# Expert loop written out for all 64 experts, second hidden part padded to 128 rows, eight output slots instead of four

### What does this kernel compute?

```python
logits = xf @ gate_w.T
scores = jax.nn.softmax(logits, axis=-1)
gate_vals, idx = jax.lax.top_k(scores, TOPK)           # TOPK = 6, E = 64
...
buf = jnp.full((E, CAPACITY), N, dtype=jnp.int32)      # CAPACITY = 128
buf = buf.at[fe, pos].set(ft.astype(jnp.int32), mode='drop')
xe = xpad[buf]                                          # (64, 128, 256)
h = silu(einsum('ecd,eid->eci', xe, w1)) * einsum('ecd,eid->eci', xe, w3)   # 176 hidden
ye = einsum('eci,edi->ecd', h, w2)
...
routed = (op * gate_vals.reshape(-1)[:, None]).reshape(N, TOPK, D).sum(axis=1)
z = silu(xf @ sw1.T) * (xf @ sw3.T) @ sw2.T
return (routed + z).reshape(Bb, Tt, D)
```

### What does the change do?

All eight blocks of experts are written out, so that every index is a constant; gather and scatter take their column of the slot table directly, and the copies to `src` and `dest` with their waits are gone, as are the counters (`sem_inc` on `pool_held`, `sp_held`) behind groups of waits. The second hidden part is padded from 48 to 128 columns: `he` and the second weight tile `wb_sb` get zeros there, written once by two memsets on VectorE near the start, so that its transpose gives 128 rows, ScalarE evicts both parts in one operation, and the second down matmul contracts over 128 rows. The output slots go from four to eight (`YE_R`).

```diff
-YE_R = 4
+YE_R = 8
...
-        wb_sb = sb("wb_sb", [FR, WR, L])
-        src = sb("src", [P, BLK], I32)
-        dest = sb("dest", [P, BLK], I32)
+        wb_sb = sb("wb_sb", [P, WR, L])
...
-        he = sb("he", [P, 2, FI])
+        he = sb("he", [P, 2, 2 * P])
...
-        ye = prod[:, :, :, :].rearrange("p r a c -> p r (a c)")[:, :, 0:L]
+        ye = prod[:, :, :, :].rearrange("p r a c -> p (r a c)").rearrange("p (s d) -> p s d", d=L)
...
-                sp.dma_start(wb_sb[:, r, :], wb[e, :, :]).then_inc(wb_in[j], 16)
-
+                sp.dma_start(wb_sb[0:FR, r, :], wb[e, :, :]).then_inc(wb_in[j], 16)
+
+            sp.wait_ge(s_wb_zero, 1)
...
-            with sp.Fori(2, E // BLK) as b:
+            for b in range(2, E // BLK):
                 for j in range(BLK):
                     sp.wait_ge(e_down, (b - 2) * BLK + j + 1)
-                    sp.sem_inc(sp_held, 1)
                     load_weights(b, j)
...
                 e, s = b * BLK + j, j % XR
-                pool.wait_ge(src_ready, e + 1)
                 if later(e, XR):
                     pool.wait_ge(xe_tr, e - XR + 1)
                     pool.wait_ge(gate_ready, e - XR + 1)
-                pool.sem_inc(pool_held, 1)
                 pool.indirect_dma_start(
                     out=xe[:, s, :], out_offset=None, in_=xf_dram,
-                    in_offset=bass.IndirectOffsetOnAxis(ap=src[:, j:j + 1], axis=0),
+                    in_offset=bass.IndirectOffsetOnAxis(ap=slot_token[:, e:e + 1], axis=0),
...
-                pool.sem_inc(pool_held, 1)
                 pool.indirect_dma_start(
                     out=acc_dram[i],
-                    out_offset=bass.IndirectOffsetOnAxis(ap=dest[:, j:j + 1], axis=0),
+                    out_offset=bass.IndirectOffsetOnAxis(ap=slot_token[:, e:e + 1], axis=0),
...
+            pool.wait_ge(table_step, 5)
             for j in range(FETCH):
                 fetch(0, j)
-            experts(0)
-            with pool.Fori(1, E // BLK - 1) as b:
+            for b in range(E // BLK):
                 experts(b)
-            experts(E // BLK - 1)
...
             dve.tensor_tensor(dtap, anti[:, :].unsqueeze(1).to_broadcast([P, H, P]),
                               dsk[:, :].unsqueeze(2).to_broadcast([P, H, P]), ALU.mult).then_inc(s_dmul, 1)
+            dve.memset(wb_sb[:, :, :], 0.0).then_inc(s_wb_zero, 1)
+            dve.memset(he[:, :, FI:2 * P], 0.0).then_inc(s_he_zero, 1)
             dve.wait_ge(s_dmul, 1)
...
                 if later(e, BLK):
-                    dve.wait_ge(added[j % 2], 16 * (b * (BLK // 2) + j // 2 - BLK // 2 + 1))
                     dve.wait_ge(ye_ready, e - BLK + 1)
-                dve.sem_inc(held, 1)
-                dve.tensor_copy(dest[:, j:j + 1], slot_token[:, bass.ds(e, 1)]).then_inc(dest_ready, 1)
...
-                    if not (last and j + FETCH >= BLK):
-                        index(*shift(b, j, FETCH))
...
-                act.activation(heT[:, j % 2, 0, :], HT[j % 2][:, 0:P], ACT.Copy)
-                act.activation(heT[0:FR, j % 2, 1, :], HT[j % 2][0:FR, P:2 * P], ACT.Copy).then_inc(heT_ready, 1)
+                act.activation(heT[:, j % 2, :, :].rearrange("p k c -> p (k c)"), HT[j % 2][:, 0:2 * P], ACT.Copy
+                               ).then_inc(heT_ready, 1)
...
-                pe.transpose(HT[j % 2][0:FR, P:2 * P], he[:, j % 2, P:FI], ident[:, :]).then_inc(he_tr, 1)
+                pe.transpose(HT[j % 2][:, P:2 * P], he[:, j % 2, P:2 * P], ident[:, :]).then_inc(he_tr, 1)
...
-                pe.matmul(YE[j % 2][:, 0:L], lhsT=heT[0:FR, j % 2, 1, :], rhs=wb_sb[:, r, :],
+                pe.matmul(YE[j % 2][:, 0:L], lhsT=heT[:, j % 2, 1, :], rhs=wb_sb[:, r, :],
                           start=False, stop=True).then_inc(e_down, 1)
```

More of the change, by code:

```diff
@@ L175, in build @@
         w_in = [sem(f"w_in{i}") for i in range(BLK)]
+        s_wb_zero, s_he_zero = sem("wb_rest_zeroed"), sem("he_rest_zeroed")
         wb_in = [sem(f"wb_in{i}") for i in range(BLK)]
@@ L194, in build @@
         stored = [sem(f"stored{j}") for j in range(GB)]
-        held, pool_held, sp_held = sem("waits_held"), sem("pool_waits_held"), sem("sp_waits_held")
+        held = sem("waits_held")
         onehot_ready, us_ready, zs_ready, th_ready = [sem(n) for n in (
@@ L204, in build @@
             "e_down_done", "ye_ready")]
-        eq_done, gate_ready, src_ready, dest_ready = [sem(n) for n in (
-            "eq_done", "gate_ready", "src_ready", "dest_ready")]
+        eq_done, gate_ready = sem("eq_done"), sem("gate_ready")
         added = [sem(f"added{i}") for i in range(2)]
@@ L760, in gates @@
                 dve.tensor_tensor(eq[:, j % 2, :], xe[:, s, EXP:EXP + TOPK],
-                                  iota_e[:, bass.ds(e, 1)].to_broadcast([P, TOPK]), ALU.is_equal
+                                  iota_e[:, e:e + 1].to_broadcast([P, TOPK]), ALU.is_equal
                                   ).then_inc(eq_done, 1)
@@ L772, in hidden @@
                     dve.wait_ge(he_tr, e - 1)
-                dve.tensor_tensor(he[:, j % 2, :], ge[:, j % 2, :], HH[j % 2][:, FI:2 * FI], ALU.mult
+                dve.tensor_tensor(he[:, j % 2, 0:FI], ge[:, j % 2, :], HH[j % 2][:, FI:2 * FI], ALU.mult
                                   ).then_inc(he_ready, 1)
@@ L808, in _ @@
             dve.wait_ge(table_step, 5)
-            def index(b, j):
-                dve.tensor_copy(src[:, j:j + 1], slot_token[:, bass.ds(b * BLK + j, 1)]).then_inc(src_ready, 1)
-            dve.tensor_copy(src[:, 0:FETCH], slot_token[:, 0:FETCH]).then_inc(src_ready, FETCH)
             for t in range(LEFT + 2, B):
@@ L818, in _ @@
             hidden(0, 0)
-            experts(0)
-            with dve.Fori(1, E // BLK - 1) as b:
+            for b in range(E // BLK):
                 experts(b)
-            experts(E // BLK - 1)
             gated(E // BLK - 1, BLK - 1)
@@ L1003, in _ @@
             silu(0, 0)
-            experts(0)
-            with act.Fori(1, E // BLK - 1) as b:
+            for b in range(E // BLK):
                 experts(b)
-            experts(E // BLK - 1)
         @block.tensor
@@ L1285, in _ @@
             pe.wait_ge(late_added, B - LEFT)
-            experts(0)
-            with pe.Fori(1, E // BLK - 1) as b:
+            pe.wait_ge(s_he_zero, 1)
+            pe.wait_ge(s_wb_zero, 1)
+            for b in range(E // BLK):
                 experts(b)
-            experts(E // BLK - 1)
             down(E // BLK - 1, BLK - 1)
```

### What did one profiled run look like?

The page is one execution under the profiler, slowest core; times in us unless marked ns, Lnnn a source line. Parts: engine busy times, 40 slices in busy tenths (PEclk is TensorE's granted clock), DMA queues, the critical chain, the costliest instruction groups (busy, mean ns, idle before and its releaser), DMA issues. The chain is left out here.

```text
span 448.2 us, 8537 instructions
## 1 busy us (share of the span) xinstructions
PE 368.5 (82%) x1872; PEld 258.0 (58%) x1872; DVE 281.9 (63%) x1017; ACT 137.8 (31%) x452; POOL 312.0 (70%) x392
## 2 busy tenths in 40 slices
PE   0869599889979968988999989888999989999200
PEld 0768497778868846667656544454554545655100
DVE  5799988999998999996444334344343343433144
ACT  2143013325423443753333322322323323323000
POOL 7989699499759833133678678878878788887510
PEclk9989979989998999999999999999999999999755
DMA  7999930000000000001599999999999998545589
GB/s 277 391 385 353 336 112 12 15 14 14 12 15 12 15 13 26 26 26 39 131 254 272 256 247 231 242 253 239 235 244 245 245 246 191 84 86 74 59 233 341
DMA packets 42318, 72.86 MB, mean 163 GB/s; under 512 B 4912, under 2 KB 31024, under 8 KB 42160
## 3 DMA queue, kind: packets, MB, share of 16 engines
q1 hardware_dynamic: 30000, 55.21, 36.5%
q0 software_dynamic: 12288, 17.31, 22.4%
HBM read 55.19 MB, written 17.31 MB: 162 GB/s over the span
## 5 line engine op out<-in xcount | busy, mean ns | idle before, releaser
L482 POOL DMA_INDIRECT routed_sum<-prod,dest x64 | 101.5, 1586 | 32.1 <-issue 12.9
L1239 PE MATMUL bank<-w_sb,xn 128*128 (+1 forms) x256 | 92.5, 484 | 0.3 <-ACT xn L974 0.3
L468 POOL DMA_INDIRECT qT<-token_rows,src x64 | 68.0, 1062 | 25.6 <-issue 19.5
L782 DVE TENSOR_SCALAR prod<-bank,gate 128x256 f32<-128x256 f32 x64 | 31.0, 484 | 82.3 <-PE bank L1260 55.7
L372 POOL TENSOR_TENSOR kv<-kT 128x256 f32<-128x256 f32 (+1 forms) x128 | 67.7, 559 | 1.6 <-PE bank L1036 1.6
L1239 PEld LDWEIGHTS bank<-w_sb,xn 128*128 128x128 f32 x256 | 43.4, 189 | 34.5 <-issue 20.2
L982 ACT ACTIVATE ge<-bank 128x176 f32<-128x176 f32 x64 | 20.3, 318 | 122.5 <-PE bank L1239 122.5
L536 DVE TENSOR_TENSOR prod<-bank,qT 128x128 f32<-128x128 f32 (+1 forms) x192 | 51.3, 321 | 3.1 <-PE bank L1036 2.5
L1034 PE MATMUL bank<-kv,T 128*128 128x192 f32 x128 | 36.4, 369 | 16.3 <-DVE prod L536 15.4
L1260 PE MATMUL bank<-wb_sb,xn 48*128 (+1 forms) x128 | 44.5, 428 | 0.0
L773 DVE TENSOR_TENSOR he<-ge,bank 128x176 f32<-128x176 f32 x64 | 21.6, 338 | 36.3 <-ACT ge L982 35.8
(11 more groups left out here) (121 smaller groups left out, 666.8 us busy)
## 6 DMA issues: line engine op xcount, KB each, us to landing
w_sb<-in_wa SPq DMA_DIRECT2D x64, 480.0 KB, 5.2
routed_sum<-blank SPq DMA_DIRECT2D x2, 2176.0 KB, 19.8
wb_sb<-in_wb SPq DMA_DIRECT2D x64, 48.0 KB, 4.9
token_rows<-rows SPq DMA_DIRECT2D x16, 136.0 KB, 1.7
T<-in_taps SPq DMA_DIRECT2D x4, 512.0 KB, 7.8
T<-routed_sum SPq DMA_DIRECT2D x4, 512.0 KB, 5.0
kT<-routed_sum SPq DMA_DIRECT2D x4, 512.0 KB, 5.6
out<-kT SPq DMA_DIRECT2D x4, 512.0 KB, 4.2
```

Source lines behind the costliest of these rows:

```text
L468: pool.indirect_dma_start(out=xe[:, s, :], out_offset=None, in_=xf_dram, in_offset=bass.IndirectOffsetOnAxis(ap=src[:, j:j + 1], axis=0), ...
L482: pool.indirect_dma_start(out=acc_dram[i], out_offset=bass.IndirectOffsetOnAxis(ap=dest[:, j:j + 1], axis=0), in_=ye[:, j % YE_R, :], in_o ...
L1239: last = pe.matmul(HH[j % 2][:, 0:2 * FI], lhsT=xeT[:, j % 2, k, :], rhs=w_sb[:, r, k * 2 * FI:(k + 1) * 2 * FI], start=k == 0, stop=k == 1)
```

### How fast was the old version?

| | before |
|---|---|
| time, median of 3 runs (lowest to highest) | 451.11 us (450.63 to 451.48) |
| profiled execution: its own time, its span | 449.98 us, 448.2 us |
| instructions | 8537 |
| busy share of the span: PE / DVE / ACT / POOL | 82% / 63% / 31% / 70% |
| mean bandwidth of the DMA engines | 163 GB/s, 72.86 MB |
| software DMA queue (gathers and scatters) | 12288 packets, 17.31 MB |
| granted TensorE clock, mean of the span | 0.945 |

### What did the forecast say?

The prediction took GpSimd to bound the expert stage. From 451.1 us it took 4 us for stalls, added 1 us for the memset and took about half a microsecond for the counter: 447.5 us, range 440 to 454.

### Faster or slower?

New time over old: 1.0054, so slower.

| | before | after |
|---|---|---|
| median, 13 runs each (lowest to highest) | 449.74 us (448.09 to 451.61) | 453.64 us (450.17 to 455.00) |
| ratio | | 1.0054, 95% interval 1.0035 to 1.0074 |
| profiled execution: its own time, its span | 449.98 us, 448.2 us | 450.17 us, 448.4 us |
| instructions | 8537 | 7046 |
| busy share PE / DVE / ACT / POOL | 82 / 63 / 31 / 70% | 77 / 60 / 30 / 69% |

The changed kernel is slower by about half a per cent. The medians alone are 0.87% apart, which lies outside the interval of the ratio; both say slower, and the text goes by the ratio. An execution more than 1.5% above the fastest of its kernel is left out of a ratio. The profiled execution of the changed kernel is the fastest of its 13, so its trace shows the mechanism and little of the loss.

What follows compares the result with a forecast made beforehand.

Steps and rivals of the forecast that it cites:

- GpSimd sets the pace: Expert stage, 230 to 410 us: GpSimd's scatters, gathers and the idle time before them fill all of the 180 us.
- The gap does not shrink with the loop gone: GpSimd in the expert stage: its gap of about 0.30 us should not shorten when the loop is written out.
- the half microsecond allowed for the counter: GpSimd's gaps: about half a microsecond less, for the chance that removing the counter shortens them.
- TensorE's idle time before the 48-row load goes: Expert stage: padding should remove TensorE's 18.6 us idle before the 48-row weight load, most becoming waiting for GpSimd.
- A faster TensorE and eight slots should give most of it back: -4 us: GpSimd's stalls before scatters: a faster TensorE and eight slots instead of four win back most of 4.4 us, -4 us.
- the 4.4 us of stalls: GpSimd's idle time before scatters above its floor, 21.1 - 54 x 0.31 us, taken as what can be won.
- The memset, +1 us: VectorE near the start: the new memset of 4096 elements per partition, part of it hidden, costs +1 us.
- the half of 7.7 us: Estimated duration of the new memset on VectorE near the start; 7.7 us was the most it would take.
- the row that served as a bound: Profile row, 484 ns for 256 elements, from which the memset was put at 7.7 us at most.
- The other side as it was written, 455 us with stalls that come from DMA traffic and remain: Strongest slower case: memset whole in the start-up chain, stalls remain, 451.1 + 4 = 455 us; slower overall 0.26.

### Why was the prediction wrong?

The prediction was 447.5 us, faster by about 0.8%; measured were 453.64 us against 449.74 us, slower by 0.54% (0.35 to 0.74%; the medians alone are 0.87% apart).

The main cause of the missing gain is that GpSimd's stalls in the expert stage are waits for the landing (the last semaphore mark) of the scatter two experts before, into the same sum, and the change takes none of these waits away. With four sums in place of two for the first 48 experts, so that a scatter waits for the one four before it, the idle time ahead of the scatters fell to 0.306 us each, the gap that stands there in any case, although the scatters landed no sooner (5.6 and 5.8 us after their start, median). The time fell to 443.88 us in the changed kernel and to 443.06 us in a kernel with the experts written out but no padding and four slots, ratios of 0.9866 and 0.9850 to the kernel before. Adding the two extra sums to the output is not in these times.

**GpSimd sets the pace: right.** Its scatters and gathers with their gaps fill the 180 us between 230 and 410 us before and after alike (85.7 + 21.9 + 57.4 + 16.4 us = 181.4 us after, with those that cross the window's edges).

**The gap does not shrink with the loop gone: right; the half microsecond allowed for the counter did not come.** The gap is 0.30 us before each gather after the change as well.

**TensorE's idle time before the 48-row load goes: right, and worth nothing.** It fell from 18.6 to 2.9 us in the window, and the wait for gathers before weight loads rose from 23.1 to 57.0 us. The price of the 48 rows was twice what the prediction counted: the kernel before had about 0.33 us (18.6 us over 56 experts) ahead of each pair of 48-row loads, and the same again ahead of the 128-row loads behind them, and the full-row form has neither. The Trainium skill, "TensorEngine Tiling (Array Packing)", section "Key Properties", says that a change of tiling mode drains TensorE. The trace agrees with it if a load of 48 rows is another mode, which no run here shows by itself; the load of 48 columns in the kernel before has no idle time ahead of it:

```profile
L1249 PEld LDWEIGHTS bank<-ident,he 128*48 128x48 f32 x55 | 5.7, 103 | 0.0
```

**"A faster TensorE and eight slots should give most of it back: -4 us": the step that failed.** It took the 4.4 us of stalls for waits that a faster TensorE and more output slots would end. The row of the longest one, 2.25 us, names a copy of VectorE; but that copy stands in VectorE's order behind an operation that had waited 2.07 us for the landing of a scatter, and the landing that the stalled scatter itself waited for is the same one. In five profiles 47 of 51 stalls ended 0.78 to 0.84 us behind the last mark of the scatter two before. With the change kept but four slots put back, the ratio to the kernel before was 1.0044; without padding it was 1.0016 with eight slots and 1.0013 with four: the slots gave nothing. The stalls came to 4.6 us before and 5.6 us after in the profiled executions. Whether the wait could be dropped with two sums was not tried. The Trainium skill, "DMA: Bandwidth & Descriptors", section "Rules for kernel authors", tells that an add by DMA reads its destination and writes it later, with nothing to hold it in between, and to wait for the earlier one's semaphore; no run here shows that.

**The memset, +1 us: not the cause of the loss, and its own cost in the whole was not measured.** It took 3.47 us for 4096 elements, 0.85 ns each, where the half of 7.7 us was estimated; the first convolution came 1.6 us later. The 0.85 ns are under half of the 1.9 ns per element of the row that served as a bound. The Trainium skill, "VectorE: DVE Perf Modes", section "Zero memsets can be issued as uint32 (trn2)", counts one cycle per element whatever the type; no run here has a second type to show it. With the tile zeroed by a DMA instead, the ratio stayed at 1.0058, though the first gather then began 2.85 us earlier than in the changed kernel (206.39 against 209.24 us): the stalls of that execution were 8.9 us against 5.6.

**The other side as it was written, 455 us with stalls that come from DMA traffic and remain:** half of it came true. The stalls are waits for landings and remained. That weight loads make the landings late is read from the traces (medians of 5.3 to 5.8 us while they run, 3.8 us behind the last one) and was not tried by itself. The memset was not the rest.

**Where the half per cent comes from stays open.** The changed kernel, the one with four slots put back and the one with the tile zeroed by a DMA, all with the padded TensorE work, lay at 1.0044 to 1.0058, the two kernels without padding at 1.0013 and 1.0016, with overlapping intervals. With four sums the two forms are 0.16% apart, too little for these intervals to tell from nothing or from the 0.3 to 0.4% of before. A path that fits most of it: a scatter lands late when the next weight load is issued 0.6 to 1.8 us behind its start (mean stall of the scatter two behind 0.26 us, against 0.03 to 0.07 us otherwise). TensorE, rid of its idle time, waits for its gathers and so issues the loads at other moments: 5 of 42 scatters had the load in that band in the kernel before, 17 in the changed one, 30 and 31 in the other two padded ones. With each load held back until a later gather had landed, which leaves 10 of 42 in the band, the ratio was 1.0005 (0.9973 to 1.0036), with three of its 12 executions, at 453.96 us and more, left out. Against the path stands that the stalls of that kernel's profiled execution still came to 5.7 us, and that the kernel with eight slots and no padding had only 11 of 42 in the band, but 8.1 us of stalls, at 1.0016. One profile of each kernel is too little to weigh that, and the changed kernel's is of its fastest execution.

### What carries over to other kernels?

When one engine fills a stage, list its stalls one by one and set each against every wait of that instruction, the landing of its own earlier transfers too, before crediting a faster neighbour with removing them. Adds by DMA into one sum that wait for each other are a chain of landings: here two more sums ended the stalls, at a cost for adding them up that was not measured, and four more buffers did not. Speeding up an engine that waits also moves the moment at which it releases the next transfer; here the moments of the weight loads moved, and whether that cost the half per cent is open.

### What did the runs show of the hardware?

A scattering add of 128 rows of 1 KB took 3.8 us from its start to its landing behind the last weight load (DMA engines 50 to 56% busy), and 5.3 to 5.8 us (medians) while 528 KB of weights per expert were loaded (DMA engines 93 to 98% busy). GpSimd started the waiting scatter 0.78 us behind the last mark, and 0.81 to 0.84 us in the kernel before, which has a counter instruction behind the waits. The gap where no wait ends last is 0.31 us before a scatter in both. That the counter makes the difference of some 0.04 us is likely, but no run took it out alone.
